# Latent attention beside a mixture of experts: tiles of 32 queries x 4 heads in place of 128 queries x 1 head

## The chip, the cores and the metric

The kernel runs on one core of a Trainium2 chip. The metric is the device time of one execution in microseconds, as the median of several runs; before the change it is 614.6 us (three runs, 614.57 to 616.64). The profile is of one further execution.

## What is computed

A block with layer norm, a multi-head latent attention (4 batches of 512 tokens, width 256, 16 heads of 128 + 64 query columns, 128 value columns, a key/value rank of 64) and, beside it, a mixture of 64 experts with the best 8 for each token and at most 64 tokens an expert. All is float32.

```python
xn = layernorm(x)                                        # x: (4, 512, 256)
q   = (rms_norm(xn @ w_q_a, g_q_a) @ w_q_b)              # 16 heads x (128 nope + 64 rope)
kv_a = xn @ w_kv_a                                       # 64 latent + 64 rope key
kv  = rms_norm(kv_a[..., :64], g_kv_a) @ w_kv_b          # 16 heads x (128 key + 128 value)
q_full, k_full = concat(q_nope, rotary(q_pe)), concat(k_nope, rotary(k_pe))
attn = softmax(where(causal, q_full @ k_full.T / sqrt(192), -inf))
out_attn = (attn @ v).reshape(B, S, 16 * 128) @ w_o
scores = softmax(xn @ router_w.T); w, idx = top_k(scores, 8); w /= w.sum(-1)
# each expert takes its first 64 tokens: silu(x @ w_gate) * (x @ w_up) @ w_down, weighted by w
return x + out_attn + ffn(xn)
```

## The kernel before

The kernel is written engine by engine, with semaphores by hand: each engine has one program, in order, and waits on counts that the others raise. The key weights are folded into the query weights and the value weights into the output weights, so that all heads share one 128-row key (64 latent + 64 rotary rows, `KT`) and one 64-column value matrix (`V`). Queries and keys are kept as a high and a low half-precision part, and a score is the sum of three half-precision products.

The stages are: layer norm, first projections, routing and folding of weights (up to about 130 us); the queries, 64 steps of four heads x 128 tokens (`queries`, up to about 209 us), where `q_high` on ScalarE (L593) and `q_low` on VectorE (L830) write the two parts; attention together with the experts (to about 565 us); the last projection (`project_out`, L1247) and the store.

The attention stage is a sequence of 128 units. A unit is a block of 128 queries of one batch (`IORDER` runs 3, 2, 1, 0) for a pair of heads `hp`, s = 0 and 1; block i sees (i + 1) x 128 keys. The passes over `hp` are eight: the first and the last are written out, the six between are the body of a loop (`Fori`). Beside four units runs one pair of experts, a part (f = 0 to 3) with each unit: transposes of the token rows (L1181), gate and up product (L1188), transpose of the hidden rows (L1193), down product (L1198).

Of unit g these steps are made:
- `scores` (TensorE, L1138 to L1141): for each head three half-precision products of 128 queries with the keys and a product of identity and mask over the last 128 columns, into one bank a head; two units have banks. It waits until the exponentials of unit g - 2 are done.
- `row_max` (VectorE, L895) over both heads, `exps` (ScalarE, L614, with sums), `recip` (VectorE, L901).
- `norm` (GpSimd, L421) multiplies the rows by the reciprocal, a head at a time, after a one-element instruction that takes the wait (`meet`, L401). For the units in `DVE_NORM`, block 0, VectorE does the second head (L906), right behind `recip`.
- `probs_t` (TensorE, L1157): transposes of 128 x 128, one for each key block and head, into two banks.
- `pt_out`: VectorE copies head 0 (L912), ScalarE head 1 (L622), to `PT`.
- `values` (TensorE, L1168): for each key block and head a float32 product of 64 columns, head 0 in the upper and head 1 in the lower half of bank 6; in the trace each is two records. `o_high` (ScalarE, L627) and `o_low` (VectorE, L918) write the two parts into the query's place.

In its step g each engine has this order. TensorE: experts, scores of g + 3, transposes of g + 1, values of g. VectorE: o_low of g - 1, experts, row_max of g + 3, recip of g + 2, pt_out of g + 1. ScalarE: o_high of g - 1, experts, exponentials of g + 2, pt_out of g + 1. GpSimd: norm of g + 2, and each fourth step the indirect gather of token rows (`fetch`, L409) and the indirect add of results (`add_rows`, L429). SP loads expert weights four pairs ahead (`load_weights`).

Of the kernel before, what the change touches and what calls it, by code (L numbers as in the profile page):

```python
# [14 lines left out]
P = 128  # L15
# [27 lines left out]
IORDER = [3, 2, 1, 0]  # L43
UNITS = B * QB

DVE_NORM = (0,)
# [4 lines left out]
def table():  # L51
# [17 lines left out]
    c[:, C_MASK:C_MASK + P] = np.where(p[None, :] > p[:, None], -1e30, 0.0)  # L69
# [3 lines left out]
def mla_moe_kernel(nc, h, w_q_a, g_q_a, w_q_b, w_kv_a, g_kv_a, w_kv_b, w_o, router_w, w_gate, w_up,  # L73
# [7 lines left out]
    with ExitStack() as ctx:  # L81
# [9 lines left out]
        Q = qreg[:, :].rearrange("p (b h s l q) -> p b h s l q", b=B, h=HP, s=2, l=2)  # L91
# [88 lines left out]
        PT = [lot(2 * S).rearrange("p (s k) -> p s k", s=2) for _ in range(2)]  # L180
# [67 lines left out]
        def unit(u):  # L248
            return u // QB, IORDER[u % QB]

# [13 lines left out]
        def _(sp):  # L264
# [76 lines left out]
            sp.wait_ge(s_pv, UNITS * HP)  # L341
# [24 lines left out]
        def _(pool):  # L366
# [31 lines left out]
            def meet(cell):  # L398


                pool.tensor_tensor(small[0:1, 32 + cell:33 + cell], cst[0:1, 0:1], cst[0:1, 0:1], ALU.add)  # L401

            def fetch(q, p):
# [4 lines left out]
                meet(8 + q)  # L408
# [4 lines left out]
            def norm(g, u):  # L413

                _, i = unit(u % UNITS)
                nk = (i + 1) * P
                pool.wait_ge(s_rin, g + 1)
                meet(u % 4)
                for s in range(1 if i in DVE_NORM else 2):
                    t = PR[u % 4][:, s, 0:nk]  # L420
                    pool.tensor_scalar(t, t, rinv[:, u % 4, s:s + 1], 1.0, ALU.mult, ALU.mult).then_inc(s_nrm[s], 1)  # L421

            def add_rows(q, p):
# [4 lines left out]
                meet(4 + q)  # L428
# [22 lines left out]
            for u in range(2):  # L451
                norm(u, u)
# [5 lines left out]
            def step(hp, last):  # L458
                for u in range(UNITS):
                    g = hp * UNITS + u  # L460
                    q = u // 4
                    if not last or u + 2 < UNITS:
                        norm(g + 2, u + 2)
                    if u % 4 == 0 and not (last and q == 3) and not (isinstance(hp, int) and hp == 0 and q == 0):
                        fetch((q + 1) % 4, hp * 4 + q + 1)
                    if u % 4 == 3:
                        add_rows(u // 4, hp * 4 + u // 4)

            step(0, False)
            with pool.Fori(1, HP - 1) as hp:  # L470
                step(hp, False)
            step(HP - 1, True)


            def base(n, b):
# [11 lines left out]
        def _(act):  # L487
# [173 lines left out]
            def attend(hp, last):  # L661
                for u in range(UNITS):
                    g = hp * UNITS + u
                    if u > 0:
                        o_high(g - 1, hp, u - 1)
# [621 lines left out]
```

## Time and profile before

The profiled execution has a span of 613.1 us from the first to the last instruction; the median of the timed runs is 614.6 us.

| stage, us from the start | TensorE busy | VectorE | ScalarE | GpSimd | TensorE clock |
|---|---|---|---|---|---|
| 0 to 60, norm and first projections | 45.65 | 38.01 | 28.72 | 19.55 | 1.00, 0.75 |
| 60 to 130, weights, routing, first queries | 66.33 | 45.51 | 39.77 | 29.94 | 0.80 |
| 130 to 209, queries | 70.12 | 68.41 | 49.43 | 64.69 | 1.00 |
| 209 to 220, begin of attention | 9.78 | 6.46 | 5.93 | 5.33 | 0.84 |
| 220 to 542, attention and experts | 321.71 | 246.75 | 215.91 | 215.39 | 1.00 |
| 542 to 563, its end | 20.12 | 15.45 | 13.81 | 13.64 | 1.00 |
| 563 to 613, last projection, store | 43.38 | 7.81 | 0.71 | 24.94 | 0.97 |

The figures are busy microseconds in each stretch; an engine that is busy for the whole of a stretch sets its length, if its work is not itself stretched by waits. Matmuls overlap one another, so the time of one is read from the distance between starts, not from its own duration. The clock is the granted one, as a share of 2.4 GHz.

### The profile page before, as it was taken

The numbers are of one execution on the slowest core, as the hardware profiler recorded it, in microseconds if no ns is written. First come the engines' busy times: TensorE is split into PE (matmuls) and PEld (weight loads), VectorE is DVE, ScalarE is ACT, GpSimd is POOL, SyncE is SP. The second block draws the span as 40 slices with busy tenths as digits, with TensorE's granted clock in tenths as the row PEclk, the third lists the DMA queues.
The fourth block names the chain that finished last, engine by engine and source line by source line (L and its number), as shares of the span: only waits on it lengthen the run. The fifth ranks groups of instructions, "written<-read, shape, count | busy, mean of one in ns | idle before, by whom it ended". The sixth has DMA issues, their size and how long they took to land.

```text
span 613.1 us, 15737 instructions
## 1 busy us (share of the span) xinstructions
PE 577.1 (94%) x4698; PEld 395.2 (64%) x4698; DVE 428.4 (70%) x1172; ACT 354.3 (58%) x1118; POOL 373.5 (61%) x669
## 2 busy tenths in 40 slices
PE   3979998999899699999999999999999999998996
PEld 2645565555555577767777677777776777766885
DVE  6665366989899577777787786877878778776111
ACT  2852455766657567666666666666766666665000
POOL 0047014988879756766757667567676675765464
PEclk9995569999999899999999999999999999999999
DMA  8991040000000323333423333333333332320774
GB/s 294 233 384 67 1 111 1 2 1 1 0 0 4 66 44 70 98 78 70 98 69 96 76 73 85 74 96 66 71 94 77 92 71 69 98 40 11 195 220 144
DMA packets 62996, 52.68 MB, mean 86 GB/s; under 512 B 15600, under 2 KB 61552, under 8 KB 62704
## 3 DMA queue, kind: packets, MB, share of 16 engines
q1 hardware_dynamic: 55824, 42.36, 24.0%
q0 software_dynamic: 6144, 9.44, 9.3%
q10 hardware_dynamic: 992, 0.43, 0.3%
q8 instruction: 19, 0.31, 0.2%
q14 instruction: 17, 0.14, 0.1%
HBM read 38.86 MB, written 13.34 MB: 85 GB/s over the span
## 4 chain that ended last, share of the span: by engine, by line
PE 63%; DVE 3%; POOL 2%; DMA 1%; issue 1%; ACT 0%; SPq 0%; DVEq 0%; POOLq 0%
PE psum L1168 14%; PE psum L1157 13%; PE psum L1247 7%; PE psum L1138 7%; PE psum L1139 6%; PE psum L1140 6%; PE psum L1188 3%; PE psum L1141 2%; PE psum L1181 2%; PE psum L1198 2%; PE psum L1193 1%; DVE queries L830 1%; DMA first_by_slot<-first_tokens 1%; POOL work L421 1%; DVE work L823 0%
## 5 line engine op out<-in xcount | busy, mean ns | idle before, releaser
L421 POOL TENSOR_SCALAR work<-work,small 128x512 f32<-128x512 f32 (+3 forms) x224 | 132.8, 653 | 0.0
L614 ACT ACTIVATE work<-psum,small 128x512 f32<-128x512 f32 (+3 forms) x256 | 131.8, 524 | 0.5 <-DVE small L895 0.5
L401 POOL TENSOR_TENSOR small<-constants 1x1 f32<-1x1 f32 x192 | 55.1, 287 | 110.2 <-DVE small L901 108.0
L895 DVE TENSOR_REDUCE small<-psum 128x2 f32<-128x1024 f32 (+3 forms) x128 | 105.2, 822 | 11.7 <-PE psum L1141 9.6
L1157 PE MATMUL psum<-constants,work 128*128 128x128 f32 x640 | 102.0, 282 | 0.8 <-POOL work L421 0.5
L1168 PE MATMUL psum<-work,values 128*64 128x128 f32 x1280 | 98.1, 283 | 0.4 <-DVE queries L918 0.4
L622 ACT ACTIVATE work<-psum 128x512 f32<-128x512 f32 (+3 forms) x128 | 56.2, 439 | 67.2 <-PE psum L1157 67.2
L1157 PEld LDWEIGHTS psum<-constants,work 128*128 128x128 f32 x640 | 70.0, 142 | 19.3 <-POOL work L421 8.8
L1106 PE MATMUL psum<-work 128*128 128x512 f16 x320 | 79.4, 379 | 1.6 <-DVE work L811 1.6
L1168 PEld LDWEIGHTS psum<-work,values 128*64 128x64 f32 x1280 | 67.3, 136 | 20.6 <-issue 16.7
L1138 PE MATMUL psum<-keys_t,queries 128*128 128x512 f16 (+3 forms) x256 | 77.5, 303 | 1.4 <-DVE queries L830 1.4
L1139 PE MATMUL psum<-keys_t,queries 128*128 128x512 f16 (+3 forms) x256 | 76.9, 300 | 0.0
L1140 PE MATMUL psum<-keys_t,queries 128*128 128x512 f16 (+3 forms) x256 | 76.9, 300 | 0.0
L918 DVE TENSOR_TENSOR queries<-psum,queries 128x128 f32 (+1 forms) x128 | 37.0, 289 | 52.0 <-ACT queries L627 52.0
L439 POOL TENSOR_TENSOR work<-work,constants 128x256 f32<-128x256 f32 x64 | 46.7, 729 | 30.3 <-ACT work L588 30.2
L912 DVE COPY work<-psum 128x512 f32<-128x512 f32 (+3 forms) x128 | 60.9, 475 | 0.5 <-PE psum L1157 0.5
L627 ACT ACTIVATE queries<-psum 128x128 f32 (+1 forms) x128 | 35.3, 276 | 40.9 <-PE psum L1168 40.9
L588 ACT ACTIVATE work<-psum 128x512 f32<-128x512 f32 x64 | 38.1, 599 | 35.9 <-DVE work L823 34.4
L1141 PE MATMUL psum<-causal_mask,identity_bf 128*128 128x128 bf16 x256 | 56.3, 220 | 0.0
L429 POOL DMA_INDIRECT moe_sums<-work,indices x32 | 51.9, 1623 | 5.7 <-issue 5.7
L830 DVE TENSOR_TENSOR queries<-psum,queries 128x512 f16<-128x512 f32 (+1 forms) x64 | 43.7, 683 | 13.8 <-ACT queries L593 13.7
L614 ACT ACTIVATION_READ_ACCUMULATOR work<-psum,small 128x1 f32 x256 | 52.5, 205 | 0.0
(143 smaller groups left out, 1018.1 us busy)
## 6 DMA issues: line engine op xcount, KB each, us to landing
work<-in_L_ffn_w_gate_dram SPq DMA_DIRECT2D x32, 192.0 KB, 2.6
work<-in_L_ffn_w_up_dram SPq DMA_DIRECT2D x32, 192.0 KB, 2.7
work<-in_L_ffn_w_down_dram SPq DMA_DIRECT2D x32, 192.0 KB, 3.2
moe_sums<-queries SPq DMA_DIRECT2D x1, 4224.0 KB, 17.2
work<-moe_sums SPq DMA_DIRECT2D x32, 128.0 KB, 2.5
queries<-in_L_attn_h_dram SPq DMA_DIRECT2D x4, 512.0 KB, 8.0
queries<-in_L_attn_w_o_dram SPq DMA_DIRECT2D x1, 2048.0 KB, 26.2
token_rows<-work SPq DMA_DIRECT2D x1, 2048.0 KB, 22.0
```

The lines of the kernel that those rows point to most:

```text
L421: pool.tensor_scalar(t, t, rinv[:, u % 4, s:s + 1], 1.0, ALU.mult, ALU.mult).then_inc(s_nrm[s], 1)
L614: ins = act.activation(PR[u % 4][:, s, 0:nk], bank[:, 2 * (u % 2) + s, 0:nk], ACT.Exp, bias=nmax[:, u % 4, s:s + 1], accum_out=sums[:, u % ...
L622: act.activation(PT[u % 2][:, 1, 0:nk], bank[:, 5, 0:nk], ACT.Copy).then_inc(s_pte[1], 1)
L895: dve.tensor_reduce(nmax[:, u % 4, :], bank[:, x:x + 2, 0:(i + 1) * P], AX.X, ALU.max, negate=True)\
L912: dve.tensor_copy(PT[u % 2][:, 0, 0:nk], bank[:, 4, 0:nk]).then_inc(s_pte[0], 1)
L1106: ins = pe.matmul(bank[:, n, :], x, w[c], start=(k == 0), stop=(k == 4))
L1138: pe.matmul(o[:, 0:nk], q[0], k[0], start=True, stop=False)
L1139: pe.matmul(o[:, 0:nk], q[0], k[1], start=False, stop=False)
L1140: pe.matmul(o[:, 0:nk], q[1], k[0], start=False, stop=False)
L1141: ins = pe.matmul(o[:, i * P:nk], identb[:, :], maskb[:, :], start=False, stop=True)
L1157: ins = pe.transpose(bank[:, 4 + s, k * P:(k + 1) * P], PR[u % 4][:, s, k * P:(k + 1) * P], ident)
L1168: ins = pe.matmul(bank[64 * s:64 * s + 64, 6, 0:P], V[:, b * QB + k, :], PT[u % 2][:, s, k * P:(k + 1) * P], start=(k == 0), stop=(k == i))
```

## The change

A unit is now a tile t of 32 queries, for four heads at a time: the 128 rows of a score product are 4 heads x 32 queries, a unit g has two such groups (s = 0, 1), and two units (c = 0, 1) cover the 16 heads of a tile. There are 16 tiles a batch, and 128 units as before. The scores of tile t end at its own 32-query boundary, 32 (t + 1) keys; the mask product begins 32 columns before that and runs to the next 128-key boundary, so that the exponentials, transposes and value products still cover whole key blocks (`blocks(t)` = t // 4 + 1). The order is blocks 3, 0, 2, 1 in batch 0, four tiles each, and 15, 0, 14, 1, ... 8, 7 in the others.

The value products of both units of a tile are one set of matmuls, 256 columns each, after odd units and ahead of the next transposes. `o_high` and `o_low` follow once for two units and write to an own layout (`OUTS`). VectorE normalises the second group of tiles 12 to 15. `meet` is gone; its wait is on the normalisation or transfer itself. Queries are written by `q_high` and `q_low` in runs of 32. The heads of the folding stage are taken in another order (`HORDER`). The loops over passes of TensorE, VectorE, ScalarE and GpSimd are written out, as is TensorE's loop of `project_out`. The core of the diff:

```diff
-IORDER = [3, 2, 1, 0]
-UNITS = B * QB
-DVE_NORM = (0,)
+QT = 32
+NT = S // QT
+TORDER = [[4 * i + n for i in (3, 0, 2, 1) for n in range(4)]]
+TORDER += [[t for n in range(NT // 2) for t in (NT - 1 - n, n)]] * (B - 1)
+UNITS = B * NT * 2
+DVE_NORM = (12, 13, 14, 15)
...
-    c[:, C_MASK:C_MASK + P] = np.where(p[None, :] > p[:, None], -1e30, 0.0)
+    c[:, C_MASK:C_MASK + P] = np.where(p[None, :] > p[:, None] % QT, -1e30, 0.0)
...
+        def unit(g):
+            b, v, c = g // (2 * NT), g // 2 % NT, g % 2
+            return b, TORDER[b][v], c
+        def keys(t):
+            return QT * (t + 1)
+        def blocks(t):
+            return t // 4 + 1
...
-            def norm(g, u):
...
-                meet(u % 4)
+            def norm(g):
+                _, t, _ = unit(g)
                 pool.wait_ge(s_rin, g + 1)
+                for s in range(1 if t in DVE_NORM else 2):
+                    x = PR[g % 4][:, s, 0:keys(t)]
+                    pool.tensor_scalar(x, x, rinv[:, g % 4, s:s + 1], 1.0, ALU.mult, ALU.mult).then_inc(s_nrm[s], 1)
...
+                act.activation(QW[:, one(b), 4 * i:4 * i + 4, n // 2, 0, :, n % 2, :].rearrange("p a t k q -> p (a t) k q"),
+                               bank[:, 4 + n, :].rearrange("p (k t q) -> p t k q", k=4, t=4), ACT.Copy).then_inc(s_qhi, 1)
...
+                dve.tensor_reduce(nmax[:, g % 4, :], bank[:, x:x + 2, 0:keys(t)], AX.X, ALU.max, negate=True)\
...
+            def o_low(v):
+                b, t, _ = unit(2 * v)
+                dve.wait_ge(s_ohi, v + 1)
+                o = [OUTS[:, b // 2, t // 4, b % 2, l, :, t % 4 * QT:(t % 4 + 1) * QT] for l in range(2)]
+                dve.tensor_tensor(o[1], heads(bank[:, 6, 0:2 * P], HP), o[0], ALU.subtract).then_inc(s_olo, 1)
...
+            for g in range(UNITS):
+                if g % 2 == 0 and g > 0:
+                    o_low(g // 2 - 1)
+                experts(g)
+                if g + 3 < UNITS:
+                    row_max(g + 3)
+                if g + 2 < UNITS:
+                    recip(g + 2)
+                if g + 1 < UNITS:
+                    pt_out(g + 1)
...
-                    pe.matmul(o[:, 0:nk], q[1], k[0], start=False, stop=False)
-                    ins = pe.matmul(o[:, i * P:nk], identb[:, :], maskb[:, :], start=False, stop=True)
+                    pe.matmul(o[:, 0:nk], q[1], k[0], start=False, stop=True)
+                    ins = pe.matmul(o[:, nk - QT:n], identb[:, :], maskb[:, 0:n - nk + QT], start=False, stop=True,
+                                    skip_group_check=True)
...
-            def values(g, u):
+            def values(v):
...
-                for k in range(i + 1):
+                for k in range(blocks(t)):
                     for s in range(2):
-                        ins = pe.matmul(bank[64 * s:64 * s + 64, 6, 0:P], V[:, b * QB + k, :],
-                                        PT[u % 2][:, s, k * P:(k + 1) * P], start=(k == 0), stop=(k == i))
+                        ins = pe.matmul(bank[64 * s:64 * s + 64, 6, 0:2 * P], V[:, b * QB + k, :],
+                                        PT[:, :, s, k * P:(k + 1) * P], start=(k == 0), stop=(k == blocks(t) - 1))
...
-            def attend(hp, last):
-                for u in range(UNITS):
-                    g = hp * UNITS + u
-                    experts(g, hp, u)
-                    if not last or u + 3 < UNITS:
-                        scores(g + 3, hp if u + 3 < UNITS else hp + 1, (u + 3) % UNITS)
-                    if not last or u + 1 < UNITS:
-                        probs_t(g + 1, (u + 1) % UNITS, hp * 4 + (u + 1) // 4)
-                    values(g, u)
-            attend(0, False)
-            with pe.Fori(1, HP - 1) as hp:
-                attend(hp, False)
-            attend(HP - 1, True)
+            for g in range(UNITS):
+                experts(g)
+                if g + 3 < UNITS:
+                    scores(g + 3)
+                if g % 2 == 1:
+                    values(g // 2)
+                if g + 1 < UNITS:
+                    probs_t(g + 1)
```

## Rows read from the trace of the kernel before

**Rows 1.** Busy time, share of the span and instructions by engine (page, part 1)

```profile
PE 577.1 (94%) x4698; PEld 395.2 (64%) x4698; DVE 428.4 (70%) x1172; ACT 354.3 (58%) x1118; POOL 373.5 (61%) x669
```

**Rows 2.** Stretches: length, busy by engine (instructions), TensorE clock, DMA share, GB/s

```profile
220.00:353.00 133.00, 132.88 (x1288) 94.04 (x1286) 101.79 (x278) 89.14 (x326) 89.20 (x182) 1.00 0.34 77
...
238.18:249.25 11.07, 11.06 (x112) 7.84 (x109) 8.38 (x23) 7.46 (x27) 7.44 (x17) 1.00 0.37 83
...
370.94:382.00 11.06, 11.05 (x111) 7.82 (x108) 8.49 (x23) 7.39 (x27) 7.40 (x17) 1.00 0.35 80
```

**Rows 3.** Timeline of TensorE, one round of four units: start, us, line, shapes, count

```profile
370.77 0.82 PE L1188 MATMUL psum<-work 128*64 128x192 f32 x8
371.52 0.39 PE L1138 MATMUL psum<-keys_t,queries 128*128 128x512 f16 x1
...
372.94 0.61 PE L1157 MATMUL psum<-constants,work 128*128 128x128 f32 x4
373.48 0.88 PE L1168 MATMUL psum<-work,values 128*64 128x128 f32 x12
374.29 0.32 PE L1193 MATMUL psum<-constants,work 128*96 128x128 f32 x1
...
375.52 0.41 PE L1157 MATMUL psum<-constants,work 128*128 128x128 f32 x2
...
377.75 1.32 PE L1157 MATMUL psum<-constants,work 128*128 128x128 f32 x8
379.00 0.44 PE L1168 MATMUL psum<-work,values 128*64 128x128 f32 x4
379.37 0.50 PE L1181 MATMUL psum<-constants,work 128*128 128x128 f32 x2
379.70 0.22 PE L1138 MATMUL psum<-keys_t,queries 128*128 128x128 f16 x1
...
380.15 0.82 PE L1157 MATMUL psum<-constants,work 128*128 128x128 f32 x6
```

**Rows 4.** Timeline of weight loads, the same four units; idle before, releaser

```profile
378.41 0.42 PEld L1157 LDWEIGHTS psum<-constants,work 128*128 128x128 f32 x4 [0.25 <-POOL work L421]
```

**Rows 5.** Timeline of GpSimd, the same four units

```profile
374.80 0.28 POOL L401 TENSOR_TENSOR small<-constants 1x1 f32<-1x1 f32 x1 [1.50 <-DVE small L901]
...
378.71 0.18 POOL L401 TENSOR_TENSOR small<-constants 1x1 f32<-1x1 f32 x1 [0.36 <-DVE small L901]
```

**Rows 6.** Timeline of VectorE, the same four units

```profile
373.25 0.26 DVE L937 TENSOR_TENSOR work<-psum,work 128x96 f32<-128x96 f32 x1
...
374.55 0.15 DVE L901 RECIPROCAL small<-small 128x2 f32<-128x2 f32 x1
374.74 0.29 DVE L906 TENSOR_SCALAR work<-work,small 128x128 f32<-128x128 f32 x1
374.94 0.42 DVE L912 COPY work<-psum 128x256 f32<-128x256 f32 x1
...
375.73 0.96 DVE L895 TENSOR_REDUCE small<-psum 128x2 f32<-128x768 f32 x1 [0.17 <-PE psum L1141]
376.60 0.15 DVE L901 RECIPROCAL small<-small 128x2 f32<-128x2 f32 x1
376.67 0.27 DVE L912 COPY work<-psum 128x128 f32<-128x128 f32 x1
```

**Rows 7.** Groups of VectorE by line and shape: busy us, mean ns, idle before

```profile
L895 DVE TENSOR_REDUCE small<-psum 128x2 f32<-128x1024 f32 x32 | 38.8, 1213 | 0.0
...
L823 DVE TENSOR_TENSOR work<-psum,constants 128x256 f32<-128x256 f32 x64 | 25.7, 407 | 0.4 <-PE psum L1106 0.4
```

**Rows 8.** Instruction queues and one weight load: packets, MB; KB, us to landing (page)

```profile
q8 instruction: 19, 0.31, 0.2%
q14 instruction: 17, 0.14, 0.1%
...
work<-in_L_ffn_w_gate_dram SPq DMA_DIRECT2D x32, 192.0 KB, 2.6
```

More of the change, by code:

```diff
@@ L246, in mla_moe_kernel, with normed_by_dve @@
         block = ctx.enter_context(nc.Block())
-        def unit(u):
-            return u // QB, IORDER[u % QB]
+        def unit(g):
[5 more added lines that the diff above has]
+            return t // 4 + 1
+        def normed_by_dve(g):
+            return sum(unit(n)[1] in DVE_NORM for n in range(g + 1))
         def heads(a, n=NH):
@@ L450, in _ @@
                 rope((B - 1) * 16 + m, m)
-            for u in range(2):
-                norm(u, u)
+            for g in range(2):
+                norm(g)
             pool.wait_ge(s_qt, 4 * NB)
@@ L456, in _ @@
             pool.wait_ge(s_moe0, 16)
-            def step(hp, last):
-                for u in range(UNITS):
-                    g = hp * UNITS + u
[L461 to L472, printed above, removed]
+            for g in range(UNITS):
+                p = g // 4
+                if g + 2 < UNITS:
+                    norm(g + 2)
+                if g % 4 == 0 and 0 < p < PAIRS - 1:
+                    fetch((p + 1) % 4, p + 1)
+                if g % 4 == 3:
+                    add_rows(p % 4, p)
             def base(n, b):
@@ L914, in o_low @@
-            def o_low(g, hp, u):
-                b, i = unit(u)
-                dve.wait_ge(s_ohi, g + 1)
-                o = [Q[:, b, one(hp), 0, l, i * P:(i + 1) * P].rearrange("p a q -> p (a q)") for l in range(2)]
-                dve.tensor_tensor(o[1], bank[:, 6, 0:P], o[0], ALU.subtract).then_inc(s_olo, 1)
-            def experts(g, hp, u, last):
-                q, f = u // 4, u % 4
-                p = hp * 4 + q
+                dve.tensor_copy(PT[:, c, 0, 0:n], bank[:, 4, 0:n]).then_inc(s_pte[0], 1)
@@ L1123, in queries, with scores @@
                         pe.wait_ge(s_nope, 4 * NB - 2 * (15 - m))
-                        scores(m - 14, 0, m - 14)
+                        scores(m - 14)
                     q_t(g, m)
-            def scores(g, hp, u):
-                b, i = unit(u)
-                nk = (i + 1) * P
+            def scores(g):
+                b, t, c = unit(g)
+                nk, n = keys(t), blocks(t) * P
                 after(pe, s_exp, g - 1)
                 for s in range(2):
-                    o = bank[:, 2 * (u % 2) + s, :]
-                    q = [Q[:, b, one(hp), s, l, i * P:nk].rearrange("p a q -> p (a q)") for l in range(2)]
+                    o = bank[:, 2 * (g % 2) + s, :]
+                    q = [Q[:, b, t, c, l, s * P:(s + 1) * P] for l in range(2)]
                     k = [KT[:, l, b * S:b * S + nk] for l in range(2)]
@@ L1244, in project_out @@
                 for hp in range(HP):
[L1245 removed]
+                    o = [OUTS[:, b // 2, n, b % 2, l, hp, :] for l in range(2)]
                     for k, (x, w) in enumerate(((0, 0), (0, 1), (1, 0))):
```

231 lines of the change are left out of this document (102 added, 129 removed).

## The prediction

> **What bounds the kernel now.** I read the busy shares first: TensorE is busy 94% of the span and every other engine 70% or less [rows 1]. The table by stage comes next. From 220 to 353 us TensorE is busy for 132.88 of 133 us, at full granted clock; VectorE, the next, for 101.79, 77% [rows 2]. So the attention stage, from about 211 to 565 us, is bound by TensorE, and it is very regular: the work between one gate/up product (L1188) and the next, four attention units and one pair of experts, takes 11.06 us. I call that a quartet; there are 32, so 354 us. A quartet of the pass that is written out (238 to 249 us) and one of the loop body (371 to 382 us) take the same time [rows 2]. This unit is what I price.
>
> Inside a quartet [rows 3] the starts on TensorE give the prices, since matmuls overlap and their own durations do not. A unit of 512 keys takes 1.42 us for its score and mask products (371.52 to 372.94), that is 2 x (3 x 512 + 128) = 3328 columns at 0.427 ns; a unit of 128 keys takes 0.45 us for 1024 columns (379.70 to 380.15), with one matmul every 0.06 us. So time goes by columns (0.44 ns here), and the weight loads are hidden down to 128 columns. Value products take 0.81 us for three key blocks and 0.37 us for one: 0.22 us a block and 0.15 us a call. The eight transposes of the 512-key unit take 1.25 us where four take 0.54, because the second head's loads start 0.25 us late, released by GpSimd's normalisation [rows 4].
>
> **The change, part by part.** The number of units (128), transposes, exponential columns and key blocks stays; what differs is the following.
>
> *Score and mask columns.* The keys of four old units are 1280, those of four new ones 4 x 272 = 1088 on average: 6 x 192 = 1152 columns fewer. The mask is 128, 96, 64 or 32 wide, 80 on average, instead of 128: 8 x 48 = 384 fewer. Together 1536 x 0.427 = 0.66 us a quartet. But products under 128 columns are new, and no row has one. Bounds: they cost by columns (0.66), or as much as one of 128 columns, 0.06 us. In the second case the masks save nothing, nor do the scores of tiles 0 to 3, and 864 columns a quartet are left: 0.37 us. The nearest row, 128 columns at 0.06 us, is still what its columns cost, so I stay near the first end: 0.60 us. On this the Trainium skill speaks against the change: TensorE: Matmul & The Clock Gate, Back-to-back issue gap, has about 81 ns a matmul at 128 columns and 131 ns at 512 in a stream of loads and products. By these figures a column would be worth 0.13 ns and the gain 0.2 us a quartet; the trace has 0.06 us at 128 and about 0.22 us at 512, so the measurement decides, and the rule stays as a rival.
>
> *Value products of two units together.* 256 columns a matmul and half as many calls: the 0.43 us per two blocks stays, two of four calls go, 2 x 0.15 = 0.30 us. Some of this is the switch to and from the products on half the columns, and the values now stand between scores and transposes, away from the experts' half-column products, so part of it may come back: 0 to 0.30, I take 0.20.
>
> *Normalisation.* Tiles 12 to 15 give their second head to VectorE, where before only the 128-key units did, so the 0.25 us wait goes: 0 to 0.25; I take all, because what comes late there instead is counted below. The six small GpSimd instructions of a quartet (`meet`, 0.18 us [rows 5]) go; GpSimd is idle in front of them, so this shortens only the way from reciprocal to normalisation.
>
> So a quartet without new waits is 11.06 - 0.60 - 0.20 - 0.25 = 10.0 us (9.85 to 10.7).
>
> *The new wait.* Value products now come before the next transposes, at odd units, and need VectorE's copy (`pt_out`) of transposes made one step earlier. Behind the experts and scores of that step TensorE asks for it soon. On VectorE that copy stands in the queue behind row_max of the unit three ahead, recip, and now its normalisation. I lay it out where the small pair of a quartet meets the large units of the next one, counted from the start of the small unit's transposes. TensorE: two transposes and the switch, about 0.33 (as for the two from 379.37 to 379.70 [rows 3]); the down product of the experts about 0.5 (estimate); scores of the next small unit 0.45 or less: it wants the copy at 1.2 to 1.33. VectorE: row_max starts 0.21 after TensorE's next start (375.52 [rows 3], 375.73 [rows 6]); for two heads of 480 keys, by 1.21 us for 1024 and 0.96 for 768 elements [rows 6, 7] and the next start 0.09 before the end, recip follows at 1.27. Normalisation starts 0.19 after recip (374.55 to 374.74). It occupied 0.20 us for 128 elements (374.74 to 374.94); at 1.0 ns an element more, 480 take 0.55, at half of that 0.38. The copy then starts at 1.8 to 2.0, takes 0.27 and releases TensorE at about 2.2 to 2.4. TensorE waits 0.9 to 1.2 us. Queued behind it are the next transposes and all that follows; ScalarE's copies and its reading of the value bank wait for them. For 416 keys the same sum gives 0.7 to 0.9. This happens where the next large tile is 12 to 15: four times in each of the batches 1 to 3, so 12 x 0.95 = 11.4 us (0 to 20).
> Where the next large tile is 8 to 11 there is no normalisation in between: recip at about 1.05, copy 1.12 to 1.4 or 1.54, asked for at 1.4 to 1.67: nothing to 0.1.
>
> *Batch 0* has runs of eight units of like size. In the run of 480-key units the copy comes about 0.3 us before it is asked for. In the run of one-block units a step on TensorE is about 1 to 2 us, but the experts' gating ends 2.7 us after the gate/up product starts (370.77 to 373.25 + 0.26 [rows 3, 6]), so TensorE waits there: about 0.7, and as much again behind it on normalisation and the GpSimd transfers, twice 1.5 = 3 us; with 2 us for small waits elsewhere: 5 (0 to 9).
>
> *At nothing:* queries are written in runs of 32, for which the nearest row is L823 (256 elements in runs of 32: 0.407 us [rows 7]) against a plain copy of 256 (0.42 [rows 6]): 64 x 0.01 either way. The order of heads in the setup changes no instruction. Per-engine waits become constants; TensorE's written and looped passes pace alike [rows 2]. The weight queue of SP and the last projection keep their work; the last pass of o_high and o_low is wider, +0.3, but the last units are smaller: 0.
>
> *Sum.* 32 x 10.0 = 320, + 11.4 + 5 = 336.4 against 354: -17.6 us. The profiled execution has a span of 613.1 us and the median is 614.6, so 1.5 us lie around it: 613.1 - 17.6 + 1.5 = **597.0**.
>
> **Rivals.**
> *No new wait:* VectorE normalises at half the time an element and the chain before it closes up. For it: the 0.09 us of overlap from one VectorE row to the next; against: row_max alone puts recip at 1.27. 32 x 9.95 + 3 = 321: 582.
> *Narrow products cost as 128 columns:* the change does not do all it says. 0.23 us a quartet lost: 604. For it: each has its own load; against: at 128 columns a load costs nothing that shows.
> *The columns are worth a third:* each product pays also for its own weight load, which does not shrink with the keys, so that 0.2 of the 0.60 us is left: 0.4 x 32 = 13 lost, 610. Against: the two prices of [rows 3], 0.427 and 0.44 ns a column at 512 and 128. This is what the page's figures above would give.
> *GpSimd takes the shared port first:* GpSimd's small instruction took 0.28 us beside VectorE's normalisation (374.80 [rows 5]) and 0.18 alone, and both now normalise the same unit at the same time. Should GpSimd be first, VectorE's 0.6 us part waits as long, and the copy behind it: 12 x 0.6 = 7 us: 604. Against: VectorE started 0.06 us earlier. SBUF - State Buffer, SBUF: two separate sides, in the Trainium skill, calls that port an exclusive lock held for a whole instruction; the one row that shows both agrees.
> *Slower: the written-out code is not fetched in time.* Three copies of a pass become eight. The instruction queues carried 0.45 MB in 36 packets (q8 the most, 19 [rows 8]), so five more copies are at most 60 packets more. If one on TensorE's path costs what a weight load takes to land, 2.6 us [rows 8], the sum is level with before at 7 of them and at 618 with 8. Against: the passes that are written out today run at 11.06 to 11.07 us a quartet.
>
> **How the numbers follow.** Forecast 0.50; no new wait 0.14; narrow products 0.11; little by columns 0.05; the port 0.08; code 0.07; what I have not seen (mostly VectorE late in all quartets, near or above the old time) 0.05. About 0.5%, 3.1 us, is what a measurement can tell from no change: 611.5 to 617.7. Faster: 0.50 + 0.14 + 0.11 + 0.08, less a tail, 0.82; the rest is 0.07 same and 0.11 slower. The range reaches to the good rival with its usual part of the wait, 584, and over the narrow products and the port to 610.
>
> **What would show it.** Quartets of about 10.0 us with small next tiles, and of 11 us where tiles 12 to 15 come next, with value products released by VectorE's copy; no late load in transposes by GpSimd; masks of 32 columns starting less than 0.06 us apart. The forecast falls if quartets are alike, if narrow products are 0.06 us, if TensorE waits on its own queue, or if the query stage grows.

## Result and profile after

The changed kernel takes 597.88 us (median of four runs, 596.55 to 599.33), the kernel before 614.65 us beside it: a ratio of 0.9728, 95% interval 0.9711 to 0.9744, faster by 2.7%. The forecast was 597.0, in a range of 584 to 610. The profiled execution of the changed kernel took 596.55 us with a span of 594.7 us, so 18.4 us less than the span of 613.1 us before.

The page's busy shares, which answer to [rows 1], then its chain of work that ended last, by engine (PE is TensorE, PEld its weight loads, DVE VectorE, ACT ScalarE, POOL GpSimd):

```profile
PE 548.4 (92%) x4058; PEld 358.5 (60%) x4058; DVE 417.5 (70%) x1108; ACT 337.0 (57%) x1054; POOL 333.7 (56%) x477
...
PE 49%; DVE 7%; issue 5%; POOL 5%; ACT 1%; DMA 1%; POOLq 0%; SPq 0%; DVEq 0%
```

TensorE has 28.7 us less to do, but the span is only 18.4 us shorter: about 10 us have become time in which it waits. The table of stretches shows where (length, busy by engine with instructions, clock, DMA share, GB/s). The first row is the query stage, the second answers to the first of [rows 2], then come two quartets:

```profile
130.00:209.00 79.00, 70.93 (x410) 40.87 (x408) 69.76 (x157) 49.37 (x93) 65.75 (x92) 1.00 0.04 3
220.00:353.00 133.00, 128.48 (x1108) 84.20 (x1107) 100.67 (x269) 87.14 (x322) 78.78 (x115) 1.00 0.35 81
383.57:394.58 11.01, 10.18 (x88) 6.37 (x87) 8.41 (x24) 6.90 (x28) 5.21 (x9) 1.00 0.36 82
425.70:435.71 10.01, 10.01 (x88) 6.89 (x87) 7.65 (x21) 6.78 (x28) 7.25 (x11) 1.00 0.48 110
```

All that lies ahead of attention is as long as before: the first gate/up product starts at 216.05 us, and started at 215.89. In attention, at full granted clock throughout, TensorE is no longer always busy, and quartets are no longer alike. From one gate/up product to the next (L1190 now) the distances in batches 1 to 3 are 11.57, 11.02, 10.82, 10.66 where the next large tile is 12 to 15 (I call these heavy; the first of batch 1 has 11.14) and 9.63, 10.01, 10.05, 10.14 where it is 8 to 11 (light). Their means are 10.98 and 9.96 us, twelve of each; all 31 were 11.05 to 11.07 before. The work is not quite the same in each: the first heavy quartet of a batch holds 24 transposes and the first light one 16, the others 20 as before. The light quartets with 20 have a mean of 10.07 us, and this is the one to compare with 11.06. In the light quartet above TensorE is busy for the whole 10.01 us, in the heavy one it is idle for 0.83. TensorE in that heavy quartet (start, us, line, shapes, idle before and releaser):

```profile
389.26 0.19 PE L1142 MATMUL psum<-causal_mask,identity_bf 128*128 128x64 bf16 x1
389.29 0.41 PE L1159 MATMUL psum<-constants,work 128*128 128x128 f32 x2
389.63 0.65 PE L1200 MATMUL psum<-work 96*64 96x256 f32 x4
390.22 0.20 PE L1138 MATMUL psum<-keys_t,queries 128*128 128x64 f16 x1
390.26 0.19 PE L1139 MATMUL psum<-keys_t,queries 128*128 128x64 f16 x1
390.29 0.19 PE L1140 MATMUL psum<-keys_t,queries 128*128 128x64 f16 x1
...
390.45 0.21 PE L1142 MATMUL psum<-causal_mask,identity_bf 128*128 128x96 bf16 x1
391.48 0.65 PE L1170 MATMUL psum<-work,values 128*64 128x256 f32 x4 [0.83 <-DVE work L917]
392.06 1.09 PE L1159 MATMUL psum<-constants,work 128*128 128x128 f32 x8
```

and VectorE beside it:

```profile
389.49 1.16 DVE L900 TENSOR_REDUCE small<-psum 128x2 f32<-128x960 f32 x1 [0.37 <-PE psum L1142]
390.56 0.15 DVE L906 RECIPROCAL small<-small 128x2 f32<-128x2 f32 x1
390.75 0.47 DVE L911 TENSOR_SCALAR work<-work,small 128x480 f32<-128x480 f32 x1
391.14 0.28 DVE L917 COPY work<-psum 128x128 f32<-128x128 f32 x1
```

Counted from the transposes at 389.29, recip starts at 1.27 us, the copy at 1.85, and the value products at 2.19. The prediction had 1.27, 1.8 to 2.0 and 2.2 to 2.4. TensorE starts its last mask product at 1.16, so it would want the copy at about 1.3. From 300 to 545 us the waits of TensorE for this copy are the following (total us, times, longest); the waits of the value products' weight loads stand below, and last those of the loads of the next transposes, ended by GpSimd's normalisation:

```profile
PE psum L1170 <- DVE work L917: 7.7, 12, 0.8
...
PEld psum L1170 <- DVE work L917: 9.9, 13, 1.0
...
PEld psum L1159 <- POOL work L439: 5.3, 14, 0.5
```

This stretch holds eleven heavy quartets and a wait of 0.25 us at the end; all twelve, from 285 to 540 us, wait for 8.2 us: 0.81, 0.83, 0.66 and 0.46 in the four of a batch. The last line is no delay by itself, since the loads are idle for the same 0.39 us at this place in light quartets, where nothing is waited for. But it says that GpSimd's normalisation ended late as well, and this second chain decides two of the experiments.

### The profile page after: what moved, and what is told of

It is laid out like the page before. It is cut to its first block, busy times and chain, and to the rows that moved or that the text cites. A ratio compares the mean times of both kernels' runs of the same rounds, so it can differ in the third digit from the quotient of the medians.

```text
span 594.7 us, 12559 instructions
## 1 busy us (share of the span) xinstructions
PE 548.4 (92%) x4058; PEld 358.5 (60%) x4058; DVE 417.5 (70%) x1108; ACT 337.0 (57%) x1054; POOL 333.7 (56%) x477
## 4 chain that ended last, share of the span: by engine, by line
PE 49%; DVE 7%; issue 5%; POOL 5%; ACT 1%; DMA 1%; POOLq 0%; SPq 0%; DVEq 0%
PE psum L1170 13%; PE psum L1159 13%; PE psum L1138 5%; PE psum L1140 4%; PE psum L1139 4%; PE psum L1190 4%; DVE small L900 3%; POOL work L487 2%; PE psum L1200 2%; POOL work L489 2%; PE psum L1142 1%; PE psum L1183 1%; DVE work L917 1%; DVE queries L834 1%; DMA first_by_slot<-first_tokens 1%
## 5 line engine op out<-in xcount | busy, mean ns | idle before, releaser
L439 POOL TENSOR_SCALAR work<-work,small 128x32 f32<-128x32 f32 (+15 forms) x224 | 112.5, 515 | 127.3 <-DVE small L906 127.2
L1159 PE MATMUL psum<-constants,work 128*128 128x128 f32 x640 | 97.0, 282 | 0.6 <-DVE work L917 0.3
L900 DVE TENSOR_REDUCE small<-psum 128x2 f32<-128x832 f32 (+15 forms) x128 | 91.8, 717 | 6.9 <-PE psum L1142 6.3
L1170 PE MATMUL psum<-work,values 128*64 128x256 f32 x640 | 83.2, 389 | 9.1 <-DVE work L917 8.9
L1159 PEld LDWEIGHTS psum<-constants,work 128*128 128x128 f32 x640 | 68.0, 141 | 29.3 <-issue 19.4
L1138 PE MATMUL psum<-keys_t,queries 128*128 128x448 f16 (+15 forms) x256 | 70.6, 281 | 1.7 <-DVE queries L834 1.4
L1140 PE MATMUL psum<-keys_t,queries 128*128 128x448 f16 (+15 forms) x256 | 69.9, 279 | 0.0
L1139 PE MATMUL psum<-keys_t,queries 128*128 128x448 f16 (+15 forms) x256 | 69.9, 279 | 0.0
L1170 PEld LDWEIGHTS psum<-work,values 128*64 128x64 f32 x640 | 40.3, 136 | 33.3 <-DVE work L917 11.7
L923 DVE TENSOR_TENSOR queries<-psum,queries 128x256 f16<-128x256 f32 x64 | 27.1, 424 | 32.8 <-ACT queries L638 32.8
L1142 PE MATMUL psum<-causal_mask,identity_bf 128*128 128x32 bf16 (+3 forms) x256 | 49.4, 199 | 0.0
L458 POOL TENSOR_TENSOR work<-work 128x256 f32<-128x256 f32 x64 | 46.5, 726 | 5.0
L1113 PE MATMUL psum<-constants,work 128*128 128x128 f32 x256 | 39.4, 277 | 10.0 <-POOL work L458 9.8
```

What stands on the lines that cost most here:

```text
L439: pool.tensor_scalar(x, x, rinv[:, g % 4, s:s + 1], 1.0, ALU.mult, ALU.mult).then_inc(s_nrm[s], 1)
L900: dve.tensor_reduce(nmax[:, g % 4, :], bank[:, x:x + 2, 0:keys(t)], AX.X, ALU.max, negate=True)\
L1138: pe.matmul(o[:, 0:nk], q[0], k[0], start=True, stop=False)
L1139: pe.matmul(o[:, 0:nk], q[0], k[1], start=False, stop=False)
L1140: pe.matmul(o[:, 0:nk], q[1], k[0], start=False, stop=True)
L1142: ins = pe.matmul(o[:, nk - QT:n], identb[:, :], maskb[:, 0:n - nk + QT], start=False, stop=True, skip_group_check=True)
```

## Experiments

My theory after the result: time goes by columns where TensorE sets the pace; the pairing of value products is worth what its calls cost; heavy quartets lose to VectorE's queue. Rivals: the columns are hidden, the wait is not what those quartets cost, the written-out loop or the missing meeting of GpSimd has a part. Medians of the kernel before beside the runs were 614.2 to 615.8 us.

**Score products widened back to whole blocks.**

```diff
-                    k = [KT[:, l, b * S:b * S + nk] for l in range(2)]
-                    pe.matmul(o[:, 0:nk], q[0], k[0], start=True, stop=False)
+                    k = [KT[:, l, b * S:b * S + n] for l in range(2)]
+                    pe.matmul(o[:, 0:n], q[0], k[0], start=True, stop=False)
```

(the two other score products likewise; the added keys are not used)

> The changed kernel with only the score products widened again to the next 128-key boundary (the mask stays narrow, row_max and the normalisation keep the tile's own keys). Theory 'time goes by columns': 1152 columns a quartet at 0.427 ns are 0.49 us, 15.7 us in 32 quartets, where TensorE sets the time; in the 12 quartets that wait for VectorE's copy only the columns of the large units and of one small unit lie ahead of the wait, so a little less comes back: 612 to 614 us in place of 597.9. Rival 'a narrow product costs what one of 128 columns costs, or a third of its columns': 5 to 12 us come back, 603 to 610.

Measured: 607.94 us, ratio 0.9863 (0.984 to 0.9886). Light quartets are 10.07, 10.49, 10.49 and 10.51 us, each 0.37 to 0.48 longer, 0.43 on average. Heavy ones are 11.64, 11.23, 11.18 and 11.15: longer by 0.06, 0.21, 0.36 and 0.49. So the 1152 columns have nearly their price of 0.427 ns (0.49 us) where TensorE is hardly ever idle, and in the heavy quartets a part of them lies in the wait. That is why the whole is 10 us and not 32 x 0.49. The time by itself lies in the rival's range and below the 612 to 614 of the theory, which allowed too little for the wait; it is the light quartets that decide for the columns.

**Value products unit by unit**, first in their new place, then in the old order behind the next transposes.

```diff
-                        ins = pe.matmul(bank[64 * s:64 * s + 64, 6, 0:2 * P], V[:, b * QB + k, :],
-                                        PT[:, :, s, k * P:(k + 1) * P], start=(k == 0), stop=(k == blocks(t) - 1))
+                        ins = pe.matmul(bank[64 * s:64 * s + 64, 6, c * P:(c + 1) * P], V[:, b * QB + k, :],
+                                        PT[:, c, s, k * P:(k + 1) * P], start=(k == 0), stop=(k == blocks(t) - 1))
...
-                if g % 2 == 1:
-                    values(g // 2)
+                values(g)
                 if g + 1 < UNITS:
                     probs_t(g + 1)
```

> The changed kernel with the value products of each unit made by themselves, 128 columns each, in each step between scores and transposes; o_high and o_low stay as they are. Theory of the prediction: a call costs about 0.15 us besides its columns, of which part had come back already: two calls more a quartet, 0.2 us, 6.4 us in all: 604 (598 to 608). Rival 'the cost is one of switching between products on half the columns and on all, and the changed order has as many switches as before': then this kernel has two switches more than both, 0.3 us or more a quartet, 607 to 612. Rival 'pairing is worth nothing': 598.

Measured: 636.71 us, ratio 1.0347 (1.0322 to 1.0371), outside all that was expected. The waits from 300 to 545 us say why:

```profile
PE psum L1170 <- DVE queries L923: 18.5, 27, 1.0
```

At even units bank 6 is wanted again so early that `o_low` (L923) of the tile before has not read it yet. This run has a wait of its own and tells nothing of what a call costs. The second form calls `values(g)` behind `probs_t(g + 1)`:

> The changed kernel with the value products of each unit made by themselves and put behind the next transposes, as in the kernel before. Theory of the prediction (two calls more a quartet cost 0.2 us; the wait of the large tiles belongs to the chain row_max, recip, normalisation and is met by the transposes when the values no longer stand ahead of them): quartets with small next tiles go from 9.96 to about 10.2 us, those with tiles 12 to 15 next from 11.0 to about 11.3: 605. Rival 'the new place of the value products is the whole wait': all quartets take about 10.2 us, 593. Rival 'a call costs its full 0.15 us': 10.3 and 11.4 us, 608.

Measured: 606.99 us, ratio 0.9887 (0.986 to 0.9914). Light quartets are 10.04, 10.28, 10.40 and 10.54, 0.36 longer on average; heavy ones 11.71, 11.26, 11.10 and 10.94. So pairing and its place together bring 0.36 us a light quartet; how much of it is the calls is worked out with the prediction's steps below. In the heavy ones the copy is no longer waited for, yet they are no shorter:

```profile
PE psum L1159 <- POOL work L439: 8.3, 11, 0.9
```

TensorE now waits about as long, at the transposes, for GpSimd's normalisation of the next large tile (eleven waits of 0.8 us on average).

**VectorE's normalisation: taken away, then put behind its copy.**

```diff
-DVE_NORM = (12, 13, 14, 15)
+DVE_NORM = ()
```

> The changed kernel with DVE_NORM empty, so that GpSimd normalises both groups of all tiles. Theory W (VectorE's copy stands behind row_max, recip and VectorE's normalisation): in the 12 quartets of 11 us the copy follows recip at 0.08 instead of 0.58 us, the wait of 0.8 to 0.9 us falls to about 0.4: 6 us less, 592. The late load of the second group's transposes comes to nothing much there, since two normalisations of 0.6 us end before the second group is wanted. Rival N (the prediction's term for normalisation: with GpSimd doing both groups 0.25 us a quartet is lost, in the 16 quartets with large tiles): 4 us more, 602, or with both, 596 to 598.

```diff
+            def norm_second(g):
+                _, t, _ = unit(g)
                 if t in DVE_NORM:
...
                 if g + 1 < UNITS:
                     pt_out(g + 1)
+                if g + 2 < UNITS:
+                    norm_second(g + 2)
```

> The changed kernel with VectorE's normalisation moved behind its copy in each step (recip stays ahead of it). Theory W: the copy starts 0.5 us earlier, the wait of 0.8 to 0.9 us falls to about 0.4 in 12 quartets: 5 to 6 us less, 592 to 593. Rival P (the port shared with GpSimd): VectorE's normalisation now starts behind GpSimd's and is held until that ends; the second group's transposes wait for it and the gain is given back: 597 to 600.

Measured: 593.58 us without it (0.9638, 0.962 to 0.9656) and 592.95 us behind the copy (0.9632, 0.9613 to 0.9652). Heavy quartets fall to 11.04, 10.80, 10.57 and 10.34 in the first and 11.05, 10.74, 10.53 and 10.34 in the second; light ones keep their 9.96. TensorE's wait for the copy has the same figures in both; the line is that of the first:

```profile
PE psum L1170 <- DVE work L917: 2.2, 9, 0.3
```

So the normalisation ahead of VectorE's copy costs 4 to 5 us. Behind the copy it is a help to GpSimd that brings nothing clear of noise: 592.95 against 593.58 us. The second of these kernels also has GpSimd's half of a 480-key unit both beside VectorE's and alone:

```profile
389.35 0.92 POOL L439 TENSOR_SCALAR work<-work,small 128x480 f32<-128x480 f32 x1 [2.66 <-DVE small L906]
390.95 0.67 POOL L439 TENSOR_SCALAR work<-work,small 128x480 f32<-128x480 f32 x1 [0.69 <-DVE small L906]
```

At 389.35 VectorE normalises as well (389.36 to 389.82), at 390.95 it does not until GpSimd is through.

**The copy ahead of row_max** in the steps where it comes late.

```diff
+                late = g % 4 == 2 and g + 3 < UNITS and unit(g + 3)[1] >= 12 and unit(g + 1)[1] < 12
+                if late:
+                    pt_out(g + 1)
                 if g + 3 < UNITS:
                     row_max(g + 3)
...
-                if g + 1 < UNITS:
+                if g + 1 < UNITS and not late:
                     pt_out(g + 1)
```

> The changed kernel with one edit of VectorE's order: where a small tile's second unit is followed by a large tile of 12 to 15, its copy is made ahead of row_max, recip and normalisation of the large units. Theory W (the copy's place in the queue is the wait): TensorE's wait of 0.8 to 0.9 us at the value products goes in 12 quartets, 10 us less, 588. Rival D (the chain row_max, exponentials, recip, normalisation of the second large unit is as late): row_max starts 0.4 us later, and the transposes of that unit, which TensorE now reaches 0.9 us earlier, wait about 1 us: 596 to 600.

Measured: 599.33 us (0.9758, 0.9741 to 0.9775), no gain over the changed kernel. TensorE in the same quartet as above:

```profile
391.94 0.21 PE L1145 MATMUL psum<-causal_mask,identity_bf 128*128 128x96 bf16 x1
392.07 0.65 PE L1173 MATMUL psum<-work,values 128*64 128x256 f32 x4
393.64 1.09 PE L1162 MATMUL psum<-constants,work 128*128 128x128 f32 x8 [0.92 <-POOL work L439]
```

The value products run at once, 0.13 us behind the last mask product, and the next transposes wait 0.92 us for GpSimd. The copy delayed row_max, and behind it stand recip, the normalisation and these transposes. The wait has moved by one instruction on TensorE.

**In the kernel before: the loop written out; that and no meeting; that and block 3 normalised by VectorE.**

```diff
-            with pe.Fori(1, HP - 1) as hp:
+            for hp in range(1, HP - 1):
                 attend(hp, False)
...
-                meet(u % 4)
...
-DVE_NORM = (0,)
+DVE_NORM = (3,)
```

(all four engines' loops; `meet` also in `fetch` and `add_rows`; in the third, GpSimd has both heads of block 0 again)

> The kernel before with the six looped attention passes of TensorE, VectorE, ScalarE and GpSimd written out and nothing else. Theory of the prediction: nothing, 614.6 (within 1). Rival 'the written-out code is not fetched in time': 2.6 us for each packet on TensorE's path, 620 or more. Rival 'branches and registers cost something now': 610 to 613.

> The kernel before with the passes written out and the one-element GpSimd instructions (meet) taken out. Theory of the prediction: they lie in front of nothing, 614.6. Rival: each normalisation starts 0.17 us earlier, and the 0.25 us wait of the 512-key unit's second group shrinks to about 0.1 in each quartet: 4 to 5 us less, 610.

> The kernel before with passes written out, no meet, and VectorE normalising the second head of the 512-key units instead of the 128-key ones. Theory of the prediction: the 0.25 us late load goes from each quartet, 8 us, 606.6. Rival: VectorE's copy of the 128-key unit, and with it the values, come behind that normalisation, and the wait moves there: 612 to 618.

Measured: 614.75 us (1.0006, 0.9996 to 1.0016), 610.04 us (0.9934, 0.9919 to 0.9949) and 612.0 us (0.997, 0.9959 to 0.9982). Quartets are 11.07, 10.91 and 10.98 us. The written-out code costs and brings nothing. The meeting costs 0.15 us a quartet in the old order, where the prediction had nothing. VectorE's normalisation brings no 0.25 us: it takes back 0.07. The weight loads of the eight transposes and GpSimd's normalisation ahead of them show it, first without the meeting, where the second head's loads are still late, as in [rows 4]:

```profile
386.95 1.36 POOL L419 TENSOR_SCALAR work<-work,small 128x512 f32<-128x512 f32 x2 [1.58 <-DVE small L898]
...
388.36 0.42 PEld L1154 LDWEIGHTS psum<-constants,work 128*128 128x128 f32 x4 [0.23 <-POOL work L419]
```

then with block 3 on VectorE:

```profile
386.99 0.98 POOL L419 TENSOR_SCALAR work<-work,small 128x512 f32<-128x512 f32 x1 [1.30 <-DVE small L898]
...
388.03 0.86 PEld L1154 LDWEIGHTS psum<-constants,work 128*128 128x128 f32 x8 [0.29 <-POOL work L419]
```

The second head no longer waits, but the first does. GpSimd's one head takes 0.98 us while VectorE normalises the other, and 0.68 us (half of 1.36) when GpSimd does both, so the first is ready 0.3 us later. This is not where the rival looked for the new wait.

**The meeting put back into the changed kernel** (on normalisation, `fetch` and `add_rows`).

> The changed kernel with the meeting put back on GpSimd's normalisation, its copies of the output and its additions. Theory M: the meeting's price stands in every quartet as it did in the kernel before (0.15 us of 11.06), so the light quartets go from 9.96 to about 10.1 and the time to about 602 us. Rival S: with VectorE taking half of the normalisation, GpSimd's half is not late in the light quartets; they stay at 9.96, the heavy ones move by at most 0.1, and the time is 598 to 599 us; then the 0.15 us that the old kernel gains without the meeting is, in the changed one, no term of its own.

Measured: 599.54 us (0.976, 0.9746 to 0.9773). Light quartets are 9.78, 10.01, 10.05 and 10.14, so 0.15 more in the first and nothing in three; heavy ones are unchanged to 0.01. The rival was right for these quartets: in the changed order the meeting is worth 0.04 us of a light quartet. It costs more in batch 0, whose seven quartets take 74.0 us instead of 72.5. In the heavy ones most of its time is a wait that GpSimd has anyway:

```profile
393.38 0.47 POOL L425 TENSOR_TENSOR small<-constants 1x1 f32<-1x1 f32 x1 [2.48 <-DVE small L912]
393.83 0.66 POOL L444 TENSOR_SCALAR work<-work,small 128x480 f32<-128x480 f32 x1
```

The one-element instruction takes 0.47 us while VectorE normalises (393.33 to 393.80), and the normalisation behind it 0.66 instead of the 0.94 that it takes without the meeting, so 0.28 of the 0.47 us comes back.

**Tiles eight apart.** If a heavy quartet waits because a tile of 12 to 15 follows one of 0 to 3, whose few products leave TensorE early at the copy, pairs of 15 with 7, 14 with 6 and so on should not.

```diff
-TORDER += [[t for n in range(NT // 2) for t in (NT - 1 - n, n)]] * (B - 1)
+TORDER += [[t for n in range(NT // 2) for t in (NT - 1 - n, NT // 2 - 1 - n)]] * (B - 1)
...
-DVE_NORM = (12, 13, 14, 15)
+DVE_NORM = ()
```

> The changed kernel with DVE_NORM empty and the tiles of batches 1 to 3 in the order 15, 7, 14, 6, ... 8, 0, so that the small tile ahead of a tile of 12 to 15 has two key blocks. By the same sum as the prediction's: VectorE's copy (0.42 us, ready 1.85 us after the start of the small unit's transposes) is wanted at about 1.87 us, so the wait goes; the sums of TensorE's columns stay the same. Theory W: all 24 quartets of batches 1 to 3 at 10.0 to 10.1 us, 8 us less than with DVE_NORM empty alone: 586 (584 to 589). Rival 'the wait moves to the tiles 8 to 11, now behind the smallest tiles': 0.3 to 0.5 us in 12 quartets, 590 to 593. Rival G (GpSimd with two normalisations of large tiles sets the time): 593 or more.

> The same order of tiles, with VectorE's normalisation of tiles 12 to 15 kept but put behind its copy. Theory W: as with DVE_NORM empty, 586 (584 to 589), since the wait is that of the copy and both orders take the normalisation from in front of it. Rival G (GpSimd's two normalisations of a large tile still hold the second group's transposes): this one is faster than the other by 2 us or more.

Measured: 589.43 us (0.958, 0.9561 to 0.9599), and 590.08 us (0.96, 0.9587 to 0.9614) with VectorE's normalisation kept, behind its copy. The quartets of a batch are 10.85, 11.63, 11.40, 11.16, 10.19, 8.92, 8.69 and 8.59 us, 81.4 together; with the old pairs and no normalisation on VectorE they are 82.6, in the changed kernel 83.9. I had expected 10.0 to 10.1 for each and 586 (584 to 589) in all. The number of blocks now differs from quartet to quartet, but their mean is 10.18, 0.1 above the 10.07 of a light quartet; where this rest lies stays open. TensorE's waits for the copy, and the stretch that answers to [rows 2], of the first of the two:

```profile
PE psum L1170 <- DVE work L917: 0.4, 1, 0.4
```

```profile
220.00:353.00 133.00, 131.71 (x1130) 87.23 (x1126) 97.33 (x252) 87.08 (x314) 83.08 (x126) 1.00 0.34 78
```

TensorE is idle for 1.3 us of 133 where it was for 4.5. This version is 8.5 us ahead of the changed kernel; the two with this order of tiles are the fastest of the study and differ by no more than their noise.

## Why the prediction was right, and which of its steps were not

The sum was off by 0.9 us, but that closeness is in part luck: several of its terms missed by 1 to 2.5 us, in both directions.

*Columns, 0.60 us a quartet: right where TensorE is hardly ever idle.* The widened scores give 0.43. The masks, which no run tried by themselves, have starts 0.056, 0.043, 0.028 and 0.028 us apart for 128, 96, 64 and 32 columns (medians), which for eight masks is 0.14 us less than at 128: together 0.57. The rival that a narrow product costs as one of 128 columns falls: products of 64 columns start 0.03 to 0.04 us apart (390.22 to 390.29 above). A mask of 32 columns:

```profile
417.38 0.18 PE L1142 MATMUL psum<-causal_mask,identity_bf 128*128 128x32 bf16 x1
417.40 0.32 PE L1138 MATMUL psum<-keys_t,queries 128*128 128x384 f16 x1
417.57 0.32 PE L1139 MATMUL psum<-keys_t,queries 128*128 128x384 f16 x1
```

has the next product start 0.02 us later (0.028 in the median), against 0.17 for 384 columns (0.43 ns each). The rival by which a column is worth a third falls with it. The Trainium skill (TensorE: Matmul & The Clock Gate, Back-to-back issue gap) has 131 ns at 512 columns in such a stream; the trace does not agree, with 0.17 us at 384.

*Value products, 0.20: mis-sized, the calls are worth 0.10.* The 0.36 us that the old order costs is mostly something else. There TensorE waits for GpSimd in the light quartets too. Four transposes of tile 6, with the late load of the second group, first in the run with the old order, then in the changed kernel:

```profile
457.93 0.88 PE L1159 MATMUL psum<-constants,work 128*128 128x128 f32 x4
458.36 0.20 PEld L1159 LDWEIGHTS psum<-constants,work 128*128 128x128 f32 x2 [0.23 <-POOL work L439]
458.73 0.66 PE L1170 MATMUL psum<-work,values 128*64 128x128 f32 x8
...
450.42 0.61 PE L1159 MATMUL psum<-constants,work 128*128 128x128 f32 x4
450.95 0.65 PE L1200 MATMUL psum<-work 96*64 96x256 f32 x4
```

From start to start they take 0.80 us in the one and 0.53 in the other. In the light quartet of 10.28 us they take 0.72, and it is 0.26 longer than its 10.01 in the changed kernel: 0.16 is that wait, and 0.10 is left for the calls. The other light quartets give 0.08 to 0.10 when the waits of both kernels are taken out. So of the 0.30 us most did come back, as "part of it may come back" allowed, and what the new place brings beside that is that GpSimd is in time.

*Normalisation, 0.25: about the right size, for a reason that holds in half of the quartets.* 11.06 less 0.57 and 0.10 is 10.39, and 10.07 was measured: 0.3 us are gone. I read them as the late loads of the kernel before: its eight transposes took 1.25 us, and take 0.93 and 1.00 in the heavy quartet above (from 392.06 and 393.59). There it is VectorE's doing. Without its part GpSimd's second group is late again, as here in the run without VectorE's normalisation, and the eight take 1.13 and 1.20 us:

```profile
391.31 0.42 PEld L1159 LDWEIGHTS psum<-constants,work 128*128 128x128 f32 x4 [0.22 <-POOL work L439]
```

But the light quartets hold no tile of 12 to 15. VectorE normalises nothing there, they have their 9.96 us with and without its part, and the old order shows that the place of the value products keeps GpSimd in time. So the step "the 0.25 us wait goes" came true, and its cause, VectorE, is half right; and where it is right, VectorE's queue loses more than the loads gain, 4 to 5 us in all. In the kernel before, the same help costs 0.07 us a quartet.

The meetings got no price, since without them "only the way from reciprocal to normalisation" gets shorter. That step failed: TensorE was waiting at the end of that way. They cost 0.15 us a quartet in the kernel before, and in the changed one 0.04 of a light quartet and 1.5 us in batch 0.

So a quartet without the wait is 10.07 us where 10.0 was forecast, mostly by the calls.

*The new wait, 12 x 0.95 = 11.4: right in its place and its times, a little too large.* The 24 quartets of batches 1 to 3 take 251.3 us, and 24 x 10.07 are 241.7, so the heavy ones have 9.6 us more, 0.80 each (the first of them holds 0.4 us less of value products than the others). TensorE is idle ahead of the value products for 8.2 of them: 0.83 us for 480 keys (forecast 0.9 to 1.2) and 0.46 for 416 (0.7 to 0.9). These 1.8 us too much stand against 1.7 too little in the quartets, which is why the 24 came out at the forecast 251.4: that is luck. What the prediction did not see is that a second chain, row_max to GpSimd's normalisation to the next transposes, ends almost as late. So an order with the copy ahead of row_max, or with the value products behind the transposes, gains nothing, while taking the normalisation from in front of the copy does. The unknown of that queue, VectorE's 480 elements at 0.38 to 0.55 us, is 0.47 long, with 0.39 to the next start: the cheaper end.

*Batch 0 and the end.* Seven quartets of batch 0 take 72.5 us (forecast 75). In them TensorE is idle ahead of the hidden rows' transpose once, for 0.60 us (L1195, released by the gating on VectorE), where about 0.7 was foreseen twice, with as much again behind it. From the last gate/up product to the last projection's first it is 7.0 us, where it was 6.6 and a gain of 1.06 was forecast: the last quartet, with no scores behind it, gains nothing and pays for the wider last pass (TensorE waits 1.02 us for L923 before the projection). So the term for this end, which was put at 0, missed 1.4 us. The projection itself has 41.81 us from its first start to its last in both, and what comes behind it varies from 4.4 to 6.8 us from run to run. Batch 0 and the end cancel in part as well.

*Written-out loop, 0: right*, by the kernel before written out. The instruction queues carry 56 packets instead of 36 [rows 8], within the 60 more that the slower rival allowed, without a cost:

```profile
q8 instruction: 32, 0.52, 0.4%
...
q14 instruction: 24, 0.20, 0.1%
```

*The port:* the rival, in which GpSimd comes first and VectorE's copy waits, did not come about here. VectorE comes 0.06 us before GpSimd, so it is GpSimd that pays, 0.94 us instead of 0.67:

```profile
390.81 0.94 POOL L439 TENSOR_SCALAR work<-work,small 128x480 f32<-128x480 f32 x1 [2.66 <-DVE small L906]
```

VectorE's part takes 0.47 us here and 0.46 in the kernel with the normalisation behind the copy. That kernel also has the case of the rival, where GpSimd comes 0.15 us first, for 512 keys:

```profile
378.28 0.69 POOL L439 TENSOR_SCALAR work<-work,small 128x512 f32<-128x512 f32 x1 [2.19 <-DVE small L906]
378.43 0.83 DVE L913 TENSOR_SCALAR work<-work,small 128x512 f32<-128x512 f32 x1
...
380.88 0.48 DVE L913 TENSOR_SCALAR work<-work,small 128x512 f32<-128x512 f32 x1
```

Now VectorE pays, 0.83 us instead of 0.48. The Trainium skill (SBUF - State Buffer, SBUF: two separate sides) lets the engine that comes first keep the shared port for its whole instruction; both cases agree as to which engine waits. The wait is shorter than the overlap of the rows, though, 0.27 of 0.41 us and 0.35 of 0.54, and where the two start within 0.01 us (389.35 above) it is GpSimd that pays.

## What to carry to other kernels

Price an edit on the bound engine by the distance of starts in one repeating unit, and then lay out the queue of the engine that feeds it, row by row, at the one place where a short piece of work stands in front of a long one. When a wait ends on one instruction, look for what ends next before you move that instruction: here a second chain stood right behind, so moving the copy ahead of row_max gained nothing, and only taking the normalisation from in front of it (593.58 us without it, 592.95 with it behind) or another pairing of sizes as well (589.43 us) did. A help to one engine is paid in the queue of the helper: compare what the bound engine waits for at both. And when an experiment undoes two things at once, as the old order did with the calls and their place, look for new waits in its trace before giving the whole difference to one of them.

## What the runs showed of the hardware

- Score products of 96, 64 and 32 columns start 0.043, 0.029 and 0.025 us apart (medians), each with its own weight load, at the full granted clock. Down to 64 columns the price goes by columns; at 32 it hardly falls any more, where 0.43 ns a column would give 0.014.
- A one-element instruction of GpSimd is not a fixed price: 0.18 us alone [rows 5] and 0.47 us while VectorE normalised. GpSimd's next instruction then took 0.66 us instead of 0.94, so 0.28 of the 0.47 would have been waited for anyway.
- The same split of an elementwise step between VectorE and GpSimd made either engine's part longer, that of the later one: GpSimd's by 0.27 us when it began 0.06 us behind, VectorE's by 0.35 when it began 0.15 behind.
